# Neighbour quantiles of a graph layer: four phases gathered in units, and blocks summed in three parts

### What is the reference?

```python
mask = A != 0
rank = jnp.cumsum(mask.astype(jnp.int32), axis=1) - 1
num_nbr = mask.sum(axis=1)
m_i = jnp.where(num_nbr > 5, jnp.ceil(num_nbr / 2).astype(jnp.int32), jnp.int32(1))
remove = mask & ((rank + 1) % m_i[:, None] == 0)
keep = mask & ~remove
svals = jnp.sort(jnp.where(keep[:, :, None], x[None, :, :], big), axis=1)
for q in (0.25, 0.5, 0.75):
    idx = jnp.maximum(jnp.ceil(q * keep.sum(axis=1)).astype(jnp.int32) - 1, 0)
    picked = jnp.take_along_axis(svals, idx[:, None, None], axis=1)[:, 0, :]
    agg = agg + picked / 3
agg = jnp.where((keep.sum(axis=1) > 0)[:, None], agg, 0.)
out = (0.5 * agg + 0.5 * x) @ W.T + b + x
```

### What does the change do?

The stream has four phases (tiles 0 to 3, 4 to 7, 8 to 12, 13 to 15) and eight batches instead of six. Every phase is gathered in units. L is cut in two halves, one for tiles 0 to 7 and one for the rest. The first phase's M and S nets run after the search of tile 11. A block's sum is no longer formed by VectorE: the nets leave three parts in `work`, and TensorE accumulates three products with `W`. The other constants move into the fp16 table, `left_over` runs last, and the transposes for `base` use `ps_code` after the last search.

```diff
-PHASES = ((0, 8), (8, 13), (13, 16))
-BATCHES = ((0, 5), (5, 8), (8, 12), (12, 13), (13, 15), (15, 16))
-SU, MU = (None, 3, 2), (None, 4, 2)
-LU = 4
+PHASES = ((0, 4), (4, 8), (8, 13), (13, 16))
+BATCHES = ((0, 3), (3, 4), (4, 7), (7, 8), (8, 12), (12, 13), (13, 15), (15, 16))
+SU, MU = (2, 2, 3, 2), (3, 3, 3, 2)
+LCUT, LU = 8, 2
...
             # gpsimd
+            for f in (F1, F2, F3):
+                pool.wait_ge(s_nb[f], 1)
+                gather_m(f)
+                gather_s(f)
+                if f == F2:
+                    gather_l(0)
+            pool.wait_ge(s_nb[F4], 1)
+            gather_m(F4)
+            gather_l(1)
             pool.wait_ge(s_nbX, 1)
             gather(gX[0:XP, :], nbX[0:XP, :], s_gX)
+            gather_s(F4)
...
             # tensor
-            def agg_part(e):
-                pe.matmul(finish[e % 2], aggT[:, e, :], wT[:], start=True, stop=True).then_inc(s_y, 1)
+            def summed(e):
                 if e >= 2:
                     pe.wait_ge(s_yc, e - 1)
+                for k in range(PARTS):
+                    last = pe.matmul(finish[e % 2], work[:, PARTS * e + k, :], wT[:],
+                                     start=(k == 0), stop=(k == PARTS - 1))
+                last.then_inc(s_y, 1)
...
+                if t == 10:
+                    pe.wait_ge(s_wc, 1)
+                    turned_m(0, F1)
+                    turned_s(1, F1)
+                if t == 11:
+                    earlier(4)
+                if t == 12:
+                    compact(4)
+                    earlier(5)
...
+            earlier(7)
+            compact(6)
+            turned_m(2, F2)
+            turned_s(3, F2)
+            compact(7)
+            chosen_from(F4)
             pe.wait_ge(s_x, 16)
+            pe.wait_ge(s_word, NT)
             base_turn(0)
             base_turn(1)
-            compact(5)
...
             base_make(0)
+            l_from(1)
...
             # vector
-            def net_s(a, c, n, to, done):
-                step(V.tensor_tensor(out(s(0, 2)), a, c, ALU.min))
-                step(V.tensor_tensor(out(s(2, 4)), a, c, ALU.max))
-                settle()
-                step(V.tensor_tensor(s4[:, 4, 0:n], s4[:, 2, 0:n], s4[:, 3, 0:n], ALU.min))
-                step(V.tensor_tensor(s4[:, 5, 0:n], s4[:, 0, 0:n], s4[:, 1, 0:n], ALU.add))
-                settle()
-                V.tensor_tensor(to, s4[:, 4, 0:n], s4[:, 5, 0:n], ALU.add).then_inc(done, 1)
+            def net_s(f, e, c):
+                step(V.tensor_tensor(highs.rearrange("p k (u i) -> p k u i", i=SW), p[:, 0:SR:2], p[:, 1:SR:2], ALU.max))
+                step(V.tensor_tensor(lows, p[:, 0:SR:2], p[:, 1:SR:2], ALU.min))
+                settle()
+                V.tensor_tensor(work[:, b, c:c + n], highs[:, 0], highs[:, 1], ALU.min).then_inc(s_aggS, 1)
...
             search(11)
+            net_m(F1, E1, SCAP[F1])
+            net_s(F1, E1, 0)
+            keys(4)
+            place(4)
+            classify(5)
+            search(12)
+            keys(5)
+            place(5)
+            highest(F3)
+            search(13)
+            neighbours(F3)
...
+            search(15)
+            keys(7)
+            place(7)
+            highest(F4)
+            dve.wait_ge(s_putL, 2)
+            highest_l(LX_ROWS)
+            end_row(E4, 0, recs[F4][0][:, KEYS:FIELDS])
+            neighbours(F4)
+            second_l(LX_ROWS)
...
+            net_m(F2, E2, SCAP[F2])
+            net_s(F2, E2, 0)
+            net_l(0, E_ML, 64)
+            net_m(F3, E_ML, 0)
+            net_s(F3, E_SX, 0)
+            net_m(F4, E4, SCAP[F4])
+            net_l(1, E_ML, 64 + LHALF)
+            net_x(E_SX, 96)
+            net_s(F4, E4, 0)
             left_over()
-            net_m(gMA[:, 0:3, :], gMA[:, 3:MR, :], P, aggM[:], s_aggM)
...
```

More of the change, by code:

```diff
@@ L62 @@
 MP, XP = MR * MW, XR * XW
-PHASES = ((0, 8), (8, 13), (13, 16))
-BATCHES = ((0, 5), (5, 8), (8, 12), (12, 13), (13, 15), (15, 16))
-A_, B_, C_ = range(3)
-SU, MU = (None, 3, 2), (None, 4, 2)
-LU = 4
-CAP_L, CAP_X = LU * LW, XW
-CAPS = ((P, P, CAP_L, CAP_X), (SU[B_] * SW, MU[B_] * MW, CAP_L, CAP_X), (SU[C_] * SW, MU[C_] * MW, CAP_L, CAP_X))
+PHASES = ((0, 4), (4, 8), (8, 13), (13, 16))
+BATCHES = ((0, 3), (3, 4), (4, 7), (7, 8), (8, 12), (12, 13), (13, 15), (15, 16))
+F1, F2, F3, F4 = phases = range(len(PHASES))
+SU, MU = (2, 2, 3, 2), (3, 3, 3, 2)
+UNITS = [s + m for s, m in zip(SU, MU)]
+SCAP, MCAP = [u * SW for u in SU], [u * MW for u in MU]
+JOINT = [s + m <= P for s, m in zip(SCAP, MCAP)]
+LCUT, LU = 8, 2
+LHALF = LU * LW
+CAP_L, CAP_X = 2 * LHALF, XW
 FRAC = (0.0, 0.25, 0.5, 0.75)
@@ L74 @@
 RING = 8
[L77 to L80, removed]
+COL_M = max(SCAP)
+COL_L = COL_M + max(MCAP)
+COL_X = COL_L + CAP_L
+COLS = COL_X + CAP_X
 LX_ROWS = CAP_L + CAP_X
@@ L115, in constants @@
     h[:, H_KEY:H_ROW] = ((GROUPS << up) - GROUPS * up - 1).astype(np.int16).view(np.float16)
[L116 to L122, removed]
-    s, m = picks(S_RANKS, SW, NB_F), picks(M_RANKS, MW, NB_F)
[L124 to L131, removed]
+    h[:, H_ROW:H_LIM] = N - (P * np.arange(NT)[None, :] + np.arange(P)[:, None])
+    lim = np.zeros((4, NT))
+    for f, (lo, hi) in enumerate(PHASES):
+        lim[S, lo:hi], lim[M, lo:hi] = SCAP[f], MCAP[f]
+    lim[L, :LCUT], lim[L, LCUT:], lim[X] = LHALF, CAP_L, CAP_X
+    h[:, H_LIM:H_SEL] = (lim + np.array(FRAC)[:, None] + 0.5).reshape(-1)
+    s, m = picks(S_RANKS, SW, NB_F), picks(M_RANKS, MW, NB_F)
+    h[:, H_SEL:H_SELL] = np.concatenate([s if k == S else m for k in SEL], axis=1)
+    h[:, H_SELL:H_X5] = np.concatenate([picks(L_RANKS, LW, LX_F)] * LU, axis=1)
+    x5, x6, x7 = [picks([j for j in range(2 * h2 + 1) if j != h2], XW, LX_F) for h2 in (5, 6, 7)]
+    h[:, H_X5:H_X6] = x5
+    h[:, H_X6:H_X7] = x6 - x5
+    h[:, H_X7:H_END] = x7 - x6
+    return h, np.tile(np.array(LEAST, np.float32), (P, 1))
 def build(nc, x, adj, w, b, hconst, cconst, out):
@@ L230, in build @@
         sy = sb("sy", [P, 3, XW], F32)
[L231 to L238, removed]
+        E1, E2, E_ML, E_SX, E4 = ends = range(5)
+        PARTS = 3
+        SCRATCH = PARTS * len(ends)
+        work = sb("work", [P, SCRATCH + 13, P], F32)
         endrow = sb("endrow", [P, len(ends)], I32)
@@ L267, in build, with ex_of @@
         ps_t = pb("ps_t", [P, 2, 512], F32)
-        m_ex = 4 * NT
-        m_b, m_c, m_l, m_x, m_end, m_w, m_n, m_f, m_all = np.cumsum(
-            [m_ex, UB * NB_F, UC * NB_F, UL * LX_F, LX_F, 3, 3 * XW, NT, NT]).tolist()
         before = ps_misc[:, 0:4 * NT].rearrange("p (c t) -> p c t", c=4)
[L272 to L284, removed]
+        m_at = [4 * NT]
+        def ex_of(units, fields):
+            m_at.append(m_at[-1] + units * fields)
+            return ps_misc[:, m_at[-2]:m_at[-1]].rearrange("p (u f) -> p u f", f=fields)
+        ex = [ex_of(u, NB_F) for u in UNITS]
+        exL = [ex_of(LU, LX_F) for _ in range(2)]
+        exX = ex_of(1, LX_F)[:, 0, :]
+        xweight = ex_of(3, XW)
+        fbfront = ex_of(1, NT)[:, 0, :]
+        banks = (ps_recA, ps_recB, ps_recA, ps_recB)
+        recs = [[banks[f][0:z - a, k * FIELDS:(k + 1) * FIELDS] for k, (a, z) in enumerate(blocks(f))]
+                for f in phases]
+        recL = ps_recC[0:LX_ROWS, 0:FIELDS]
+        fbcount = ps_recC[:, FIELDS:FIELDS + NT]
         finish = [ps_recA[:, 0:D], ps_recB[:, 0:D]]
@@ L315, in build @@
         s_hot = sem("s_hot")
[L316 to L324, removed]
+        s_put = [sem(f"s_put{f}") for f in phases]
+        s_putL = sem("s_putL")
+        s_top = [sem(f"s_top{f}") for f in phases]
+        s_topL = sem("s_topL")
+        s_ex = [sem(f"s_ex{f}") for f in phases]
         s_exL = sem("s_exL")
-        s_nbA = sem("s_nbA")
-        s_nbB = sem("s_nbB")
-        s_nbC = sem("s_nbC")
+        s_nb = [sem(f"s_nb{f}") for f in phases]
         s_nbL = sem("s_nbL")
         s_nbX = sem("s_nbX")
[L331 to L338, removed]
+        s_row = sem("s_row")
+        s_g = [[sem(f"s_g{f}_{u}") for u in range(UNITS[f])] for f in phases]
+        s_gL = [[sem(f"s_gL{h}_{u}") for u in range(LU)] for h in range(2)]
         s_gX = sem("s_gX")
@@ L513, in _, with base_turned, base_made, picked @@
             nc.scalar.mul(ntri[:], TRI, -1.0).then_inc(s_diag, 1)
+            def base_turned(k):
+                act.wait_ge(s_bt, k + 1)
+                copy(xT[:, k * 512:(k + 1) * 512], ps_code[:, k % 2, :]).then_inc(s_btc, 1)
+            def base_made(k):
+                act.wait_ge(s_bo, k + 1)
+                copy(base[:, 4 * k:4 * k + 4, :].rearrange("p k d -> p (k d)"),
+                     (ps_recA, ps_recB)[k % 2][:]).then_inc(s_bc, 1)
+            def picked(i, to):
+                act.wait_ge(s_gt, i + 1)
+                n = to.shape[1]
+                nc.scalar.activation(to, ps_t[:, i % 2, 0:n], ACT.Copy, scale=THIRD / 2).then_inc(s_pk, 1)
+            def finished(e):
+                act.wait_ge(s_y, e + 1)
```

(257 more changed lines are left out.)

392 lines of the change are left out of this document (128 added, 264 removed).

### What did one profiled run look like?

One profiled execution on the slowest core, in us unless ns is written; L12 is line 12 of the kernel. 1 busy time (PEld: TensorE's weight loads), 2 busy tenths in 40 slices (PEclk: granted clock), 3 DMA queues, 4 the chain that ended last, 5 costly groups with the idle time before them and its releaser, 6 DMA issues.

```text
span 86.3 us, 1127 instructions
## 1 busy us (share of the span) xinstructions
PE 46.5 (54%) x301; PEld 25.0 (29%) x301; DVE 48.6 (56%) x225; ACT 44.6 (52%) x68; POOL 45.4 (53%) x60
## 2 busy tenths in 40 slices
PE   0040982458978564549996277899495324042000
PEld 0000220113535331114453035798362002031000
DVE  3000044440795786043986997989978999970000
ACT  5608737987787785768656804168751223011000
POOL 7998710000000005778773687787878788817700
PEclk9999999995699999955599999999975555555555
DMA  1999999999999999999999721157551012220220
GB/s 33 294 414 382 449 433 418 422 425 418 425 425 418 410 406 422 422 422 384 397 383 288 208 72 30 24 152 183 166 152 33 13 38 23 21 22 0 21 21 0
DMA packets 7192, 20.85 MB, mean 242 GB/s; under 512 B 1210, under 2 KB 4298, under 8 KB 5138
## 3 DMA queue, kind: packets, MB, share of 16 engines
q1 hardware_dynamic: 5522, 19.33, 57.7%
q0 software_dynamic: 1664, 1.46, 8.8%
HBM read 19.97 MB, written 1.38 MB: 247 GB/s over the span
## 4 chain that ended last, share of the span: by engine, by line
DMA 37%; PE 21%; issue 14%; DVE 8%; POOL 6%; SPq 4%; ACT 3%; POOLq 1%; DVEq 0%
DMA A<-adj_dram 34%; PE ps_code L694 5%; DMA gC<-x_dram,nbC 3%; DVE codes L825 3%; PE ps_misc L598 2%; POOL out_dram L490 2%; PE ps_recB L663 2%; PE ps_recA L663 2%; PE ps_code L673 2%; PE ps_recB L687 2%; SPq L394 2%; POOL gC L460 1%; POOL gX L460 1%; PE ps_code L696 1%; PE ps_t L652 1%
## 5 line engine op out<-in xcount | busy, mean ns | idle before, releaser
L519 ACT ACTIVATE mask<-A 128x2048 f16<-128x2048 uint32 x16 | 30.6, 1910 | 13.0 <-DMA A<-adj_dram 13.0
L694 PE MATMUL ps_code<-mask,diags 128*128 128x512 f16 x64 | 20.8, 458 | 13.6 <-ACT mask L519 13.6
L825 DVE MAX8 codes<-ps_code 128x8 int16<-128x128 f32 x64 | 14.1, 283 | 22.4 <-PE ps_code L696 22.4
L460 POOL DMA_INDIRECT gSA<-x_dram,nbA x4 | 4.3, 1067 | 23.0 <-issue 23.0
L694 PEld LDWEIGHTS ps_code<-mask,diags 128*128 128x128 f16 x64 | 5.8, 110 | 24.1 <-ACT mask L519 18.5
L490 POOL DMA_INDIRECT out_dram<-y,endrow x5 | 8.1, 1623 | 3.7 <-ACT y L546 2.4
L460 POOL DMA_INDIRECT gB<-x_dram,nbB x7 | 7.4, 1053 | 3.7 <-DVE nbB L869 1.9
L696 PE MATMUL ps_code<-groups,hc 128*128 128x512 f16 x16 | 7.1, 443 | 0.0
L460 POOL DMA_INDIRECT gMA<-x_dram,nbA x6 | 6.0, 999 | 1.8 <-issue 1.8
L460 POOL DMA_INDIRECT gC<-x_dram,nbC x4 | 4.5, 1125 | 1.2 <-issue 1.2
L460 POOL DMA_INDIRECT gL<-x_dram,nbL x4 | 4.2, 1055 | 1.2 <-issue 0.9
(11 more groups left out here) (208 smaller groups left out, 105.3 us busy)
## 6 DMA issues: line engine op xcount, KB each, us to landing
A<-adj_dram SPq DMA_DIRECT2D x16, 1024.0 KB, 18.5
out_dram<-base SPq DMA_DIRECT2D x4, 256.0 KB, 2.4
hc<-hconst_dram SPq DMA_DIRECT2D x1, 150.2 KB, 6.7
cc<-cconst_dram SPq DMA_DIRECT2D x1, 143.5 KB, 6.7
gB<-x_dram,nbB POOLq DMA_INDIRECT x7, 3.0
gMA<-x_dram,nbA POOLq DMA_INDIRECT x6, 6.3
hc<-hconst_dram SPq DMA_DIRECT2D x1, 81.0 KB, 2.0
out_dram<-y,endrow POOLq DMA_INDIRECT x5, 3.2
```

The costliest lines, as they stand in the source:

```text
L460: G.indirect_dma_start(to, None, x[:, :], bass.IndirectOffsetOnAxis(ap=index.bitcast(U32), axis=0), bounds_check=N - 1, oob_is_err=False). ...
L519: nc.scalar.activation(mask[:, t % MASKS, :], A[:, t % RING, :].bitcast(U32), ACT.Sign, accum_out=cnt[:, t:t + 1]).then_inc(s_mask, 1)
L694: pe.matmul(ps_code[:, t % 2, :], diags[:, q, :], mask[:, t % MASKS, q * GROUPS:(q + 1) * GROUPS], start=(q == 0), stop=False)
L825: last = V.max(codes[:, t, 8 * q:8 * q + 8], ps_code[:, t % 2, q * GQ:(q + 1) * GQ])
```

### How long did it take before?

| what | value |
|---|---|
| median of 3 runs | 89.02 us |
| profiled execution, its time / its span | 88.47 us / 86.3 us |
| busy: TensorE, VectorE, ScalarE, GpSimd | 46.5, 48.6, 44.6, 45.4 us |
| queue of the adjacency and other direct transfers | 19.33 MB |
| 38 to 54 us: busy TensorE, VectorE, granted clock | 12.29, 11.88 us, 0.83 |
| 54 to 62 us: the same | 6.99, 7.37 us, 1.00 |
| 62 to 72 us: the same | 5.07, 8.78 us, 0.59 |
| 72 to 78 us: the same | 1.72, 5.01 us, 0.50 |
| 78 to 86.3 us: the same | 0.24, 0.00 us, 0.50 |

### Did it help?

The changed kernel takes 434.53 us, the median of 4 runs (433.89 to 437.1), against 89.22 us for the kernel before beside it (88.78 to 89.51): 4.88 times as long, 95% interval 4.85 to 4.91. The profiled execution took 433.89 us, its span is 432.1 us.

A forecast was written before the change was run, and what follows sets the result against it. The prediction took VectorE to bound the kernel after the stream. It summed -1.7 us and +0.8 us for the block products to about -0.9 us, giving 88.1 us, range 85.7 to 90.3.

The forecast's parts named there:

- The bound: After the stream, VectorE sets the pace, almost never idle from 58.58 to 77.37 us in the kernel before.
- The nets behind the stream: VectorE's nets left in the tail after the stream: 16.7 to 17.3 us, against 18.8 us before.
- halving a net's width: L nets in the tail: splitting L in two gives much of the gain back, as instructions do not halve.
- the first phase's nets: M and S nets after a search in the stream: about 3.1 us added, last placing about 1 us later than 53.83.
- the less likely case: TensorE, waiting for the delayed placing, gets half clock for the last three tiles: about 1 us each, 90.5 us; slower 0.28.
- The base transposes ahead of the L selection: After the last search the transposes wait for it and stand ahead of the L selection: some 0.5 us more.
- the left-over check that moved behind the nets: The check of 1.2 us moves behind the nets, offsetting delay ahead of them; nets start near 59 us.
- The three products for each block: Behind the nets, three fp32 products at 0.39 us instead of one delay the last scatter by about 0.8 us.

### Why was the prediction wrong?

The prediction was 88.1 us, in a range of 85.7 to 90.3; measured were 434.5 us.

**What was missed altogether.** The prediction took the new units for a matter of order and width and never asked whether all rows still have a slot. The main cause of the outcome is that one does not: tiles 8 to 12 hold 64 rows of class M (7 or 8 neighbours), the changed kernel has three units of 21 rows for them, 63 slots, where the old one had 84. The one row left over starts a loop that computes single rows on VectorE, 96 counting passes of 2.35 us among them. This is shown from both sides. With the limit of that one class and phase raised by one, so that the row is not reported and its quantile part is left out, the changed kernel took 92.26 us. With the limit lowered to 63 rows in the table of the old kernel, and nothing else changed, the old kernel took 421.02 us in one run. The reason could have been read ahead: the diff sets the units, and the input's density of about 1 in 512 gives 640 rows some 57 of 7 or 8 neighbours with a standard deviation near 7 (an estimate from a Poisson count with a mean of 4), so that 63 slots are a close call and 84 were not.

**The bound.** That VectorE sets the pace behind the stream held: in the changed kernel it is busy from the first net at 63.84 to the end of the last at 80.23 us with hardly a gap.

**The nets behind the stream.** Forecast were 16.7 to 17.3 us against 18.8, measured 16.39 against 18.79 us: right in kind, and 0.3 us under the range. The forecast's own count (25 pairs of instructions at 0.53 us, eight endings at 0.2 us and 2.5 us for the X net) comes to 17.35 us, but its sum went on with the low end, 16.7, for which it gives no working. The count is high because 0.53 us is a pair over 128 columns, where 9 of the 25 pairs are over 64 to 96, at 0.39 to 0.46 us, and because an ending advances VectorE's timeline by about 0.15 us. That halving a net's width does not halve it also held. A pair of instructions over 128 columns advances the timeline by 0.53 us and one over about 256 columns by 0.79 us in the kernel before (starts of pairs, from VectorE's timeline):

```profile
59.64 0.42 DVE L911 TENSOR_TENSOR scr<-scr 128x256 f32<-128x256 f32 x1
...
60.43 0.42 DVE L914 TENSOR_TENSOR scr<-scr 128x256 f32<-128x256 f32 x1
...
72.02 0.29 DVE L941 TENSOR_TENSOR lz<-lz 128x128 f32<-128x128 f32 x1
...
72.55 0.36 DVE L944 TENSOR_TENSOR lw<-lz 128x192 f32<-128x192 f32 x1
```

So 128 more columns cost an instruction about 0.13 us, and as much again is paid whatever the width. The Trainium skill's page "Vector Engine (DVE) Microarchitecture Reference", section "Measured stream behaviour on trn2", gives 1.04 ns per column and about 75 ns per instruction, for instructions back to back. The slope agrees with these rows (0.13 us for 128 columns is 1.02 ns); the fixed part here is nearer 0.13 us, in pairs that are followed by a semaphore wait. All nets together, 3.0 us in the stream and 16.4 us behind it, weigh as much as before (1.5 and about 18.0 us): the change moves net work into the stream and saves none.

**The step that was mis-sized.** The prediction let the first phase's nets, which it moved into the stream, delay the last placing by about 1 us, and does not say where the rest of their 3.1 us would go. The last selection starts 4.93 us later, at 58.76 instead of 53.83 us. The nets push the placing of tiles 8 to 11 back by their whole 3.0 us, TensorE waits 2.6 us for it, and from 46 to 54 us it is granted half clock (0.50 of full, that is 1.2 GHz, against 1.00 in the trace before). The prediction named this as the way to a slower kernel, at about 1 us for a tile and 90.5 us in all, but held it for the less likely case. With the nets moved behind the stream, and the limit raised, the last placing ended nearly 4 us earlier and the kernel took 91.67 us, about 0.5 us less than with the nets in place, which the timing does not resolve. Of the 4.93 us, 3.0 us are thus the nets' own time, about 0.9 us what their place in the stream costs beyond it, the half clock included, and about 1 us is there with the nets moved, too, its cause open.

**The smaller terms.** The base transposes ahead of the L selection were put at 0.5 us; VectorE waited 1.23 us there, and the left-over check that moved behind the nets gave about that back. The three products for each block were put at 0.8 us more between the nets' end and the last scatter; 1.25 us were measured. The forecast read the line of one block's product, two instructions of 0.78 us together, as two products at 0.39 us; three products took 1.62 us where one took 0.77 us, so that the difference, 0.85 us, came near the forecast by luck. The other 0.4 us: the last scatter follows the one before it in both kernels, and that one waits for the X net, which now ends 0.66 us ahead of the nets' end instead of 1.05 us. Together the stages make 4.1 us on the slow side. The 92.26 us without the loop, 3.7% above the kernel before, are outside the range that was forecast: the row without a slot decides the outcome, but the new order of work would not have won without it either.

### What carries over to other kernels?

Where a change resizes buckets, slots or capacities, first count the data against them: a slow path that no profile of before shows can outweigh everything that the profile does show, here 341.7 us against stages of a few. A profile that is suddenly several times as long, with one new group of instructions, is read by asking which branch runs that did not run before, and how often (96 passes were one row). And work that is moved into a stream in fixed order can cost its whole length there when it stands between two dependent steps, here 3.0 us, however idle the engine looks nearby.

### What did the runs show of the hardware?

- A scatter of 128 single 4-byte row numbers took GpSimd 0.99 us each with 0.30 us between two, as much as a gather of 128 rows of 512 bytes (1.0 to 1.1 us): the list of one marked row cost 16 of them.
- The counting pass over 2048 fp32 columns, a comparison with a running sum, took 2.35 us (and 0.083 us to read the sum), where a comparison of 2048 int32 columns without the sum took 1.23 us in the same loop over rows. The Trainium skill's page "VectorE: DVE Perf Modes", section "The perf-mode tier table", gives 1227 ns for the plain fp32 form, and the trace agrees (1.23 us, with int32 input); for the form with a sum the measurement here is near twice that. The counting pass also compares with a value of each partition instead of a constant, so no run separates what the sum alone costs.
- The same search loop, with the same busy time on VectorE to 0.04 us, lasted 296.9 us in the changed kernel and 289.6 us in the old one with the lowered limit. The waiting that the profile puts down to nothing it shows differs, 20.4 us ahead of two instructions of the loop against 10.6 us ahead of one, and what sets it stays open.
